# Product-key FFN: other engines for three of eight outer products, and an earlier place for two feeding groups

**Profile.** How to read it: one execution, slowest core, us unless ns; L and a number is a source line. 1 busy time by engine, 2 the same in 40 slices (tenths; PEclk the granted TensorE clock), 3 DMA queues, 4 the chain that set the end, 5 groups by cost and what they waited for, 6 DMA issues and landing times. The chain is left out here.

```text
span 1031.8 us, 15933 instructions
## 1 busy us (share of the span) xinstructions
PE 903.3 (88%) x5016; PEld 729.2 (71%) x5016; DVE 776.4 (75%) x1698; ACT 687.4 (67%) x1940; POOL 182.7 (18%) x156
## 2 busy tenths in 40 slices
PE   7989987688879788788877899748999999999997
PEld 4667865577768677677775688637777777777775
DVE  4588863678686877878684788676888888888887
ACT  4788737989898988989893888333444444444444
POOL 0054400000000001000000344201122122122120
PEclk9999989898999999999988999958999999999999
DMA  8000000000000000000000000000000000000001
GB/s 255 1 1 1 2 21 1 1 1 1 1 1 1 2 1 1 1 1 1 1 2 0 1 2 1 19 6 16 15 23 22 16 23 21 17 23 19 19 15 41
DMA packets 10668, 15.38 MB, mean 15 GB/s; under 512 B 2032, under 2 KB 8816, under 8 KB 10224
## 3 DMA queue, kind: packets, MB, share of 16 engines
q1 hardware_dynamic: 10320, 13.95, 4.6%
q10 hardware_dynamic: 288, 0.68, 0.2%
HBM read 13.58 MB, written 1.05 MB: 14 GB/s over the span
## 5 line engine op out<-in xcount | busy, mean ns | idle before, releaser
L793 ACT ACTIVATE f0t_prod<-f0t_ex,f0t_rows 128x128 f32<-128x128 f32 x896 | 267.9, 390 | 0.0
L911 DVE SCALAR_TENSOR_TENSOR f0t_kept<-f0t_prod,f0t_bar 128x1024 f32<-128x1024 f32 x112 | 141.8, 1281 | 72.9 <-ACT f0t_prod L793 72.7
L1236 ACT ACTIVATE f1e_gate<-f1e_g 128x512 f32<-128x512 f32 x132 | 79.0, 599 | 171.5 <-PE f1e_g L1157 171.5
L715 PE MATMUL f0t_weight<-main_ident,f0t_kept 128*128 128x128 f32 x896 | 129.1, 291 | 34.6 <-DVE f0t_kept L911 21.5
L715 PEld LDWEIGHTS f0t_weight<-main_ident,f0t_kept 128*128 128x128 f32 x896 | 112.1, 151 | 47.5 <-DVE f0t_kept L911 27.6
L1281 DVE TENSOR_TENSOR f1e_gu<-f1e_gate,f1e_u 128x512 f32<-128x512 f32 x132 | 90.8, 688 | 49.6 <-PE f1e_u L1157 28.5
L1292 DVE TENSOR_TENSOR f1e_hid_lo<-f1e_hid,f1e_hid_hi 128x512 fp32r<-128x512 f32 x132 | 98.0, 743 | 0.1
L1288 DVE TENSOR_TENSOR f1e_hid<-f1e_gu,f1e_c 128x512 f32<-128x512 f32 x128 | 88.0, 687 | 8.4
L836 POOL TENSOR_TENSOR f0t_prod<-f0t_rows,f0t_ex 128x1024 f32<-128x1024 f32 x16 | 30.3, 1896 | 357.8 <-DVE f0t_kept L911 323.9
L1243 ACT ACTIVATE f1e_hid_hi<-f1e_hid 128x512 fp32r<-128x512 f32 x132 | 82.4, 624 | 1.1 <-DVE f1e_hid L1288 1.1
L699 PE MATMUL f0t_feed<-main_xnT,early_downT 128*128 128x256 f32 x256 | 64.5, 392 | 15.8 <-ACT f0t_act_w L784 15.8
(11 more groups left out here) (218 smaller groups left out, 1957.9 us busy)
## 6 DMA issues: line engine op xcount, KB each, us to landing
f1e_raw<-in_pairs SPq DMA_DIRECT2D x32, 192.0 KB, 2.4
main_x<-in_x SPq DMA_DIRECT2D x1, 1024.0 KB, 11.3
early_downT<-in_downT SPq DMA_DIRECT2D x1, 1024.0 KB, 8.7
early_up<-in_up SPq DMA_DIRECT2D x1, 1024.0 KB, 10.8
out_x<-main_x SPq DMA_DIRECT2D x4, 256.0 KB, 2.8
a0s_wk<-in_Wk SPq DMA_DIRECT2D x1, 512.0 KB, 4.4
a0s_wv<-in_Wv ACTq DMA_DIRECT2D x1, 512.0 KB, 6.2
a0s_wqT<-in_WqT SPq DMA_DIRECT2D x2, 256.0 KB, 7.5
```

The lines of the kernel that those rows point to most:

```text
L715: last = nc.tensor.matmul(weight_bank[turn % WEIGHTS][:, P * c:P * c + P], thresholded((half, h))[:, at:at + P], ident[:, :], is_transpose ...
L793: last = nc.scalar.activation(made(unit)[:, SUBKEYS * a:SUBKEYS * a + SUBKEYS], ex[:, n % 2, Y + SUBKEYS * h:Y + SUBKEYS * h + SUBKEYS], A ...
L911: nc.vector.scalar_tensor_tensor(thresholded(unit), made(unit), bar[:, n % 2, h:h + 1], made(unit), op0=ALU.is_ge, op1=ALU.mult, accum_out ...
L1236: nc.scalar.activation(gate[:, n % 2, :], g_bank[:, :], ACT.Silu).then_inc(silu_ready, 1)
```

**Old kernel.**

- median of 3 runs: 1034.88 us (1032.08 to 1035.21)
- the profiled execution's own time: 1033.63 us
- its span in the profile: 1031.8 us
- mean granted TensorE clock: 0.959 of full speed
- busy, TensorE / VectorE / ScalarE / GpSimd: 903.3 / 776.4 / 687.4 / 182.7 us
- pieces of outer products on ScalarE: 896, 267.9 us busy, from 175.0 us to 540.2 us
- outer products on GpSimd: 16, 30.3 us busy

**Reference program.**

```python
q = (hidden @ Wq.T).reshape(b, t, 2, HEADS, RDIM // 2) ...
sim = jnp.einsum('pbthn,hkpn->pbthk', q, keys)           # 2 sides, 4 heads, 128 keys
sx, ix = top_k(sim[0], 8);  sy, iy = top_k(sim[1], 8)
all_scores = sx[..., :, None] + sy[..., None, :]         # 64 pairs per head
all_indices = ix[..., :, None] * 128 + iy[..., None, :]
scores, pk = top_k(all_scores.reshape(..., 64), 8)
indices = take_along_axis(all_indices, pk)
w = silu(einsum('btd,bthkd->bthk', hidden, down_embed[indices])) * softmax(scores)
experts = einsum('bthk,bthkd->btd', w, up_embed[indices])
mlp = silu(hidden @ Wg.T) * (hidden @ Wu.T) @ Wd.T
return mlp + experts
```

**Patch.** Unit (0, 2) goes from ScalarE to GpSimd and unit (1, 3) from ScalarE to VectorE, which makes it at the head of `keep_picked(n, 1)`; a threshold on a unit not made by ScalarE is written in place. In odd tiles the feeding groups 6 and 7 are issued before `mix_out(n - 1, 1)` and `sims(n + 2)`, where before they came behind them. ScalarE's exponentials also wait for VectorE's own product of two tiles before. The function `shares` deals ScalarE's SiLUs out over its products, now two in the first half and three in the second.

```diff
-        BY_ACT = [(0, 0), (0, 1), (0, 2), (1, 0), (1, 1), (1, 2), (1, 3)]
-        BY_POOL = [(0, 3)]
-        BY_DVE = []
+        BY_ACT = [(0, 0), (0, 1), (1, 0), (1, 1), (1, 2)]
+        BY_POOL = [(0, 2), (0, 3)]
+        BY_DVE = [(1, 3)]
@@ TensorE
                 feeds(pair, range(SILUS, FEEDS) if even else range(2, 6))
                 weigh(n, 0, 0)
                 weigh(n, 0, 1)
+                if not even:
+                    feeds(pair, range(6, 8))
                 if n:
                     mix_out(n - 1, 1)
                 if n + 2 < TILES:
                     sims(n + 2)
                 if not even:
-                    feeds(pair, range(6, SILUS))
+                    feeds(pair, range(8, SILUS))
                 weigh(n, 1, 0)
                 weigh(n, 1, 1)
@@ ScalarE, exponentials(n)
                     act.wait_ge(pool_made, (n - 1) * len(BY_POOL))
+                    act.wait_ge(own_made, (n - 1) * len(BY_DVE))
```

**Outcome.** Faster: a run takes 1.7% less time than it did.

The changed kernel takes 1016.64 us (median of 4, 1016.29 to 1018.16), the kernel before 1035.05 us (median of 4): a ratio of 0.983, 95% interval 0.981 to 0.985, or 18.4 us less. Two units change their engine: unit (0, 2) goes to GpSimd and (1, 3) to VectorE. The third one away from ScalarE, (0, 3), was GpSimd's already.

The account below looks back on a forecast made before the run. The prediction took a chain with ScalarE nearly always busy to bound the product-key stage. Saving 1.4 us per tile over 16 tiles, some 22 us, cut to 20 for the edge tiles, gave 1034.9 - 20 = 1015 us, range 1002 to 1027.

Parts of the forecast that it names:

- ScalarE sets the period.: Product-key stage: ScalarE is nearly always busy, 21.3 us of a 23.3 us tile, and bounds the chain.
- ScalarE alone holds up VectorE: Product-key stage before the change: VectorE's waits for ScalarE are 24.9 us in six tiles.
- The units taken off ScalarE free it, and TensorE and VectorE take its place.: Per tile, ScalarE loses 4.8 us, leaving 16.5; TensorE and VectorE, each at about 20 us, become the limit.
- In exchange ScalarE gets its next feeding groups sooner.: Odd tiles: feeding groups issued before the similarities reach ScalarE earlier; no size of its own given.
- the later similarities: Odd tiles: similarities come 2.1 us later behind two feeding groups, where VectorE already waits 1.7 us for them.
- GpSimd makes two products, in slack.: Each tile: GpSimd makes two products of 1.90 us, fitting in its idle time.
- VectorE's own product costs 1.4 us.: Each tile: VectorE's added product takes at most twice 0.69 us, 1.4 us, bringing it to 19.9 us.
- A pair goes from 46.6 to 43.8 us by the hand walk.: Walking TensorE's and VectorE's orders through two tiles gives about 43.8 us against 46.6, 1.4 us less per tile.
- it would give little: First and last of 16 tiles: they give little of some 22 us, so 20 us is expected.
- The reordering could put one serial chain through odd tiles, 1045 us.: Rival, odd tiles: late similarities and VectorE's product add 28 us, less what ScalarE frees; about 1045; chance of slower 0.08.

**Why the prediction was right in its time, and where its reasons were not.**

The time, 1015 us, was met by 1016.6. The main cause of the outcome: ScalarE set the period of this stage, with 41.7 us of work and a wait of 4.3 us for feeding group 6 in each pair of tiles of 46.1 us, and the earlier groups take that wait away. With the two feeding groups moved ahead alone the kernel took 1014.5 us, 20.4 us less than before, with ScalarE's work untouched; ScalarE still fills the pair there, with 42.0 us of work and 2.3 us of waits of 44.4 us, or 0.6 of 42.75 us where the clock stayed up. With the two units moved alone it took 1021.8 us, 13.1 less; with both 1016.6. With both, ScalarE has slack and a chain of VectorE and TensorE takes 44.3 of 44.4 us. So the two gains don't add up. Of the units, the one given to VectorE helped: on top of the groups it brought 6.4 us (1008.1 us, with intervals that just touch). The one given to GpSimd on top of that cost 8.5 us, and on top of the groups alone it changed nothing (1014.6 us).

- **"ScalarE sets the period."** Right: its work and its wait fill the pair. That ScalarE alone holds up VectorE was not so even by the prediction's own rows, which have 5.1 us of waits for the similarities beside the 24.9.
- **"The units taken off ScalarE free it, and TensorE and VectorE take its place."** Right in kind. Its work fell from 41.7 to 33.0 us of a pair; the pair is now 5.0 us of VectorE, 20.1 of TensorE and 19.2 of VectorE, one behind the other. As the source of the gain it was wrong: moving the units alone brought 13.1 of the 18.4 us, and both units on top of the moved groups brought nothing.
- **"In exchange ScalarE gets its next feeding groups sooner."** This is the step that failed. It stood in the prediction without a price, while the later similarities were priced at 2.1 us. The 4.3 us wait was in the rows as the rest of ScalarE's period, so removing it was worth up to 4.3 us a pair. With the groups alone the pair fell by 3.3 us, from 46.1 to 42.75, where the clock stayed up, and by 1.7 us in the five pairs where it fell; the whole kernel gained 20.4 us. The price on the other side was near the forecast 2.1 us, but took nothing back from ScalarE: VectorE's wait for the similarities went from 1.7 to 3.4 us with the groups alone, and to 2.4 us with the whole change.
- **"GpSimd makes two products, in slack."** Wrong. GpSimd had the time, but its second product holds up VectorE: two subtractions of 32 columns take 1.25 us instead of 0.28 in every even tile but the last, on the chain. With that product given back to ScalarE the kernel took 1008.1 us, and with those subtractions put behind the mixing, all units as changed, 1005.7 us. The Trainium skill, SBUF — State Buffer, section "Who interferes with whom", states that a VectorE instruction with two SBUF inputs contends with a GpSimd instruction that reads SBUF, and that the ports they share are an exclusive lock, so that the one that comes second waits until the other has ended. By that rule the trace agrees: the held subtraction, 1.15 us long instead of 0.18, ended 0.05 us after GpSimd's product, and mixing, with one input in PSUM, ran at its usual time beside it.
- **"VectorE's own product costs 1.4 us."** It measured 1.22 us. With it given back to ScalarE the kernel took 1014.6 us, no difference that can be told.
- **"A pair goes from 46.6 to 43.8 us by the hand walk."** Measured 46.1 to 44.4: 1.7 us instead of 2.8. Between the starts of GpSimd's products of the second and the last tile, seven pairs, it is 325.2 us before and 310.8 after, 14.4 us less; the first tile gives 2.0 more, against the prediction that it would give little, and 1.3 us lies ahead of the stage's first product. The 14.4 are seven times 1.7 us and 2.5 us from two slow pairs of before (47.5 and 47.2 us). So that the total came within 2 us was in part luck: a gain per pair put too high was made up by the edges and those pairs. The walk left out the held subtraction and the clock, which at its lower level lengthened a weighing on the chain.
- **"The reordering could put one serial chain through odd tiles, 1045 us."** That chain is there, but at 44.3 us it is shorter than ScalarE's 46.0 was.

What the clock costs in the changed kernel is shown by one pair only. TensorE turns the weights of each half of a tile in two runs of transposes, two weighings, and waits some 2 us before each in the even tile's second half. All its seven pairs are at a granted clock of 0.92 and take 44.4 to 44.5 us. With useless transposes in the first of TensorE's two waits (1014.3 us in all) one pair had both weighings of the even tile's second half at the full clock and took 42.9 us, 1.5 us less than the same pair of the changed kernel; in the other six the second was still slow, and they took 44.4 to 44.7. The late subtractions won 10.9 us: their four pairs with the clock at 1.00 or 0.96 took 41.9 to 42.0 us, their three at 0.92 took 43.7 to 44.0. An estimate from these pairs: the hold of the subtractions by GpSimd is worth 1.0 us where the clock stays up and 0.4 to 0.7 where it falls, some 5 us in seven pairs, and the clock 1.5 us in each of the four others, some 6 us. Why the clock fell in some pairs and not in others is open, and so is whether the late subtractions kept it up.

**What to carry to other kernels.**

When an engine's busy time and one wait of its own add up to the period, the wait can be worth as much as the work: look first at what releases it, since here a reordering on the releasing engine brought more than moving 8.7 us of work a pair did. Before adding two gains, find the next limit, since here 20 and 13 us made 18. An engine with idle time is not free to take work: look at what its neighbour does at that moment, and with which operands.

**What the runs showed of the hardware.**

- GpSimd and VectorE hold each other up both ways. A subtraction of 32 columns with both inputs in SBUF took 1.15 us instead of 0.18 beside GpSimd's second product. The threshold of VectorE, also with two SBUF inputs, took 2.91 us instead of 1.28 in the last tile of the kernel after, beside GpSimd's second product, and that product took 2.95 us instead of 1.90. Instructions of VectorE that read one input from PSUM kept their times beside GpSimd (two mixings 1.28 us, the addition 0.28).
- The granted clock fell or didn't in pairs of tiles with the same instructions and the same first wait of 1.99 us, within one execution: with the two short subtractions behind the mixing, four pairs in a row took 41.9, 44.0, 41.9 and 43.7 us at 1.00, 0.92, 1.00 and 0.92.
- Where the fall lay decided what it cost. TensorE turns the weights of a half in two parts, two weighings. The kernel before took 46.1 us a pair with the clock at 1.00 and at 0.96, when the slow stretch lay mainly in the first weighing, and 47.2 and 47.5 us in the two pairs where the slow stretch ran on through the second (3.65 and 2.80 us instead of 1.94 for its 16 transposes) and ScalarE's feeding group came 1.0 to 1.3 us late. With the feeding groups moved alone the same cost 1.7 us a pair, 44.4 instead of 42.75 us.
